# A selective-scan vision block with routed experts: the scan's tail without filling products, squares added on VectorE, an earlier table fetch

**Profile.** The page is one execution under the profiler, slowest core; times in us unless marked ns, Lnnn a source line. Parts: engine busy times, 40 slices in busy tenths (PEclk is TensorE's granted clock), DMA queues, the critical chain, the costliest instruction groups (busy, mean ns, idle before and its releaser), DMA issues.

```text
span 135.4 us, 2421 instructions
## 1 busy us (share of the span) xinstructions
PE 123.6 (91%) x888; PEld 93.3 (69%) x888; DVE 67.1 (50%) x234; ACT 55.6 (41%) x129; POOL 33.8 (25%) x49
## 2 busy tenths in 40 slices
PE   5969999998999999999968997999999999999940
PEld 2246766753744457869926744999899999999930
DVE  1278882468467967724695284736711332031130
ACT  4154444115347997942126239200444314432400
POOL 2000006740000900000000003775286533532050
PEclk9999999999999999999999999999999999999998
DMA  3999999999999999910001100247362211100010
GB/s 70 383 402 421 386 298 257 311 319 320 310 313 306 310 294 287 285 46 0 0 0 61 60 0 0 67 110 135 92 142 53 57 31 35 29 23 0 4 35 19
DMA packets 11831, 21.23 MB, mean 157 GB/s; under 512 B 1672, under 2 KB 7226, under 8 KB 11818
## 3 DMA queue, kind: packets, MB, share of 16 engines
q1 hardware_dynamic: 10522, 18.95, 45.0%
q0 software_dynamic: 1152, 1.93, 7.1%
q10 hardware_dynamic: 144, 0.17, 0.8%
HBM read 19.51 MB, written 1.97 MB: 159 GB/s over the span
## 4 chain that ended last, share of the span: by engine, by line
PE 78%; DVE 7%; DMA 5%; ACT 4%; issue 2%; POOL 1%; SPq 1%; DVEq 0%; POOLq 0%; ACTq 0%
PE ps L1325 12%; PE ps L1312 8%; PE ps L1080 8%; PE ps L1295 6%; PE ps L1150 5%; PE ps L1316 5%; DMA arena<-wtok_dram 5%; PE ps L1042 4%; PE ps L1276 4%; PE ps L1168 4%; PE ps L1223 3%; PE ps L1176 2%; PE ps L1191 2%; PE ps L1085 2%; PE ps L1215 2%; ACT arena L649 2%
## 5 line engine op out<-in xcount | busy, mean ns | idle before, releaser
L657 ACT ACTIVATE arena<-ps,b 128x128 f32<-128x128 f32 x48 | 13.3, 375 | 28.2 <-PE ps L1316 28.2
L466 POOL DMA_INDIRECT arena<-expert_rows,tok_u x8 | 7.8, 977 | 38.4 <-DVE tok_u L938 36.3
L1325 PE MATMUL ps<-w,arena 128*128 128x192 f32 x96 | 17.0, 328 | 0.0
L1011 DVE SCALAR_TENSOR_TENSOR arena<-ps,arena 128x192 f32<-128x192 f32 x8 | 3.3, 418 | 25.3 <-PE ps L1325 21.7
L1325 PEld LDWEIGHTS ps<-w,arena 128*128 128x128 f32 x96 | 15.4, 190 | 0.2
L736 DVE SCALAR_TENSOR_TENSOR arena<-arena,vec 128x192 f32<-128x192 f32 (+1 forms) x31 | 12.7, 418 | 3.2 <-ACT arena L539 2.4
L1080 PEld LDWEIGHTS ps<-arena 128*128 128x128 f32 (+1 forms) x64 | 10.3, 189 | 5.5 <-DVE arena L736 3.7
L1080 PE MATMUL ps<-arena 128*128 128x193 f32 (+1 forms) x64 | 12.2, 337 | 1.6 <-DVE arena L736 1.6
L1085 PE MATMUL ps<-ones,mean 128*128 128x512 f32 (+1 forms) x24 | 12.3, 628 | 1.4 <-POOL mean L425 1.4
L481 POOL DMA_INDIRECT out<-arena,tok_w x8 | 8.0, 1005 | 16.7 <-DVE arena L1011 15.8
L1312 PE MATMUL ps<-xr,w1a 128*128 128x128 f32 x96 | 12.0, 275 | 0.0
(11 more groups left out here) (189 smaller groups left out, 189.4 us busy)
## 6 DMA issues: line engine op xcount, KB each, us to landing
w<-w_dram SPq DMA_DIRECT2D x9, 576.0 KB, 12.8
w1a<-w1a_dram SPq DMA_DIRECT2D x9, 384.0 KB, 10.4
arena<-wtok_dram SPq DMA_DIRECT2D x7, 480.0 KB, 8.1
w1b<-w1b_dram SPq DMA_DIRECT2D x18, 96.0 KB, 11.0
arena<-xT_dram SPq DMA_DIRECT2D x3, 512.0 KB, 7.6
win<-win_dram SPq DMA_DIRECT2D x1, 676.5 KB, 14.3
token_base<-h SPq DMA_DIRECT2D x4, 96.5 KB, 3.2
expert_rows<-u SPq DMA_DIRECT2D x1, 384.0 KB, 2.6
```

Source lines behind the costliest of these rows:

```text
L657: last = act.activation(hT[:, j % 2, f * P:(f + 1) * P], ps[:, l1_bank(j, f), l1_cols(f)], ACT.Gelu, bias=bias[:, f:f + 1])
L1325: last = mm(ps[:, 4 + j % 2, 0:D], hT[:, j % 2, f * P:(f + 1) * P], w2[:, expert(j), f], start=(f == 0), stop=(f == FC - 1))
```

**Old kernel.**

| what | value |
|---|---|
| time, median of 3 runs | 137.13 us (137.02 to 138.62) |
| the profiled execution's own time | 137.34 us |
| its span in the trace | 135.4 us |
| mean granted TensorE clock | 0.995 of full speed |
| PE, DVE, ACT, POOL busy | 91%, 50%, 41%, 25% of the span |

**Task.**

```python
h = layernorm_and_project(shifted patches of x)          # 512 tokens of 192
u = _layernorm(h)
zxbcdt = u @ W_in.T                                      # z, xBC, dt
x, Bm, Cm = silu(causal_conv(xBC));  dt = softplus(dt + dt_bias);  A = -exp(A_log)
# scan over chunks of 64, which here is a whole image:
Y = einsum('bclhn,bcshn,bhcls,bcshp->bclhp', Cm, Bm, exp(segsum(A * dt)), x * dt)
y = Y + x * D_param                                      # the skip term
y = y * silu(z)                                          # the gate
y = y * rsqrt(mean(y * y, axis=-1) + 1e-5) * norm_w      # mean of squares over 384 channels
h = h + y @ W_out.T
xt = _layernorm(h)                                       # then the experts on xt:
p, routes = max and argmax of softmax(xt @ Ws + bs)      # 9 experts, expert 0 is common to all
o[e] = gelu(xt @ W1[e] + b1[e]) @ W2[e] + b2[e]
out = h + where(routes == 0, o[0], p * o[routes] + (1 - p) * o[0])
```

**Patch.** TensorE: `ssd` no longer begins with the dummies of `FILL`, the dummy after `ssd(3)` is gone, and the wait for the last decay stands behind `ssd(1)`. VectorE adds the three squared blocks of a half into the first (`add_squares`), so `y_sums` of a half is two products instead of six and waits for one semaphore. ScalarE squares the second half after the root of the first half's variance; VectorE gates the second half after the first variance, and some of its later steps change places. `fetch_table(ACT.Gelu)` follows the exponent.

```diff
@@ -62,7 +62,6 @@
 RANKS = 2 * P
 COUNTS = RANKS + TILES * NR
 TOKS = COUNTS + TILES * NR
-FILL = (0, 1, 1, 1)
 EPS = 1e-5
 
 
@@ -289,6 +288,7 @@
         y_ready = sem("y_ready")
         y_gated = sem("y_gated")
         y_squared = sem("y_squared")
+        squares_added = sem("squares_added")
         y_sums_ready = sem("y_sums_ready")
         out_projected = sem("out_projected")
 
@@ -611,13 +611,21 @@
             for c in range(DC):
                 silu_z(c)
             fetch_table(ACT.Sqrt)
-            for half in range(2):
+
+            def square_gated(half):
+
                 for c in range(DC):
                     act.wait_ge(y_gated, half * DC + c + 1)
                     act.activation(sq[:, c, HALF[half]], acc[:, c, HALF[half]], ACT.Square).then_inc(y_squared, 1)
-            for half in range(2):
-                act.wait_ge(var_ready, 2 + TILES + half)
-                root(PAIR[half], var[:, PAIR[half]])
+
+            square_gated(0)
+            act.wait_ge(var_ready, 2 + TILES)
+            root(PAIR[0], var[:, PAIR[0]])
+            square_gated(1)
+            act.wait_ge(var_ready, 4 + TILES)
+            root(PAIR[0], bna[:, PAIR[0], 1], bias=eps[:])
+            act.wait_ge(var_ready, 5 + TILES)
+            root(PAIR[1], var[:, PAIR[1]])
 
             def keep_turned2(half):
 
@@ -629,8 +637,6 @@
                 act.wait_ge(u2T_ready[half], 2)
                 act.activation(uT[KB:P, 1, HALF[half]], uT[0:KB, 1, HALF[half]], ACT.Copy).then_inc(u2T_doubled, 1)
 
-            act.wait_ge(var_ready, 5 + TILES)
-            root(PAIR[0], bna[:, PAIR[0], 1], bias=eps[:])
             keep_turned2(0)
             double_turned(0)
             act.wait_ge(var_ready, 7 + TILES)
@@ -642,6 +648,7 @@
             double_turned(1)
             act.wait_ge(logits_less_max, 1)
             act.activation(ex[:], lg[:], ACT.Exp).then_inc(exp_ready, 1)
+            fetch_table(ACT.Gelu)
 
             def hidden0(f):
 
@@ -843,6 +850,16 @@
                     dve.tensor_tensor(by_image(acc[:, c, HALF[half]]), y, by_image(zsT[:, c, HALF[half]]),
                                       ALU.mult).then_inc(y_gated, 1)
 
+            def add_squares(half):
+
+                for c in range(1, DC):
+                    dve.wait_ge(y_squared, half * DC + c + 1)
+                    ins = dve.tensor_tensor(sq[:, 0, HALF[half]], sq[:, 0, HALF[half]], sq[:, c, HALF[half]], ALU.add)
+                    if c < DC - 1:
+                        link(ins)
+                    else:
+                        ins.then_inc(squares_added, 1)
+
             def gated_variance(half):
 
                 dve.wait_ge(y_sums_ready, half + 1)
@@ -860,7 +877,6 @@
             mix(2)
             mix(3)
             gate(0)
-            gate(1)
 
             def mixed(i):
 
@@ -873,20 +889,23 @@
                 dve.wait_ge(u2_turned, half + 1)
                 dve.tensor_copy(uT[0:KB, 1, HALF[half]], ps[0:KB, TURN[1], HALF[0]]).then_inc(u2T_ready[half], 1)
 
+            add_squares(0)
             gated_variance(0)
+            gate(1)
             rsqrt(PAIR[0])
             mixed(0)
+            add_squares(1)
             mixed(1)
-            gated_variance(1)
             moments(0, TILES + 1)
             moments(1, TILES + 2)
             variances((0, 1))
+            gated_variance(1)
+            normalise((0, 1), u2_ready)
             rsqrt(PAIR[1])
             mixed(2)
-            normalise((0, 1), u2_ready)
+            keep_turned2(0)
             mixed(3)
             moments(2, TILES + 3)
-            keep_turned2(0)
             moments(3, TILES + 4)
             variances((2, 3))
             normalise((2, 3), u2_ready)
@@ -1193,8 +1212,6 @@
 
             def ssd(i):
 
-                for _ in range(FILL[i]):
-                    dummy(0, TOKENS // 2)
                 pe.wait_ge(M_ready, i + 1)
                 pe.wait_ge(xdt_ready, i + 1)
                 for n in range(NH):
@@ -1208,12 +1225,10 @@
 
             def y_sums(half):
 
-                for c in range(DC):
-                    pe.wait_ge(y_squared, half * DC + c + 1)
-                    for n in range(2):
-                        i = 2 * half + n
-                        last = mm(ps[:, SUMS[half], n:n + 1], sq[:, c, i * P:(i + 1) * P], ones[:, 0:1],
-                                  start=(c == 0 and n == 0), stop=(c == DC - 1), skip_group_check=True)
+                pe.wait_ge(squares_added, half + 1)
+                for n in range(2):
+                    i = 2 * half + n
+                    last = mm(ps[:, SUMS[half], n:n + 1], sq[:, 0, i * P:(i + 1) * P], ones[:, 0:1], start=True, stop=True)
                 last.then_inc(y_sums_ready, 1)
 
             def out_projection(i):
@@ -1244,13 +1259,12 @@
             pe.wait_ge(decay_ready, 3)
             skip_term(0)
             ssd(0)
+            ssd(1)
             pe.wait_ge(decay_ready, TILES)
-            ssd(1)
             pe.wait_ge(xdt_ready, TILES)
             skip_term(1)
             ssd(2)
             ssd(3)
-            keep_warm(1, 0)
             pe.wait_ge(wout_scaled, DC)
             y_sums(0)
             out_projection(0)
```

**Predicted.** TensorE was taken to bound the scan's tail and the experts' layers, with VectorE the longest chain between once the dummies go. 137.1 - 2.3 - 0.8 (Gelu table) = 134.0 us; predicted 134.1 us, range 133.3 to 135.6.

**After the run.** Run time went down by 2.8%.

| | before | after |
|---|---|---|
| time, median of 4 executions | 137.16 us (137.02 to 138.62) | 133.62 us (133.47 to 133.89) |
| the profiled execution's own time | 137.34 us | 133.75 us |
| its span in the trace | 135.4 us | 132.0 us |

The ratio of after to before is 0.9721, with a 95% interval of 0.9653 to 0.9789: faster by 2.8% by this ratio; the medians differ by 3.54 us, 2.6%. The interval is wide because single executions of the kernel before lie some 1.6 us above its others.

The account below looks back on a forecast made before the run.

Parts of the forecast that it names:

- dummies fill TensorE where it bounds the end: Scan's tail, seven microseconds: TensorE runs almost without a gap, and dummies hold 39.4% of the chain of waits, 2.76 us.
- the shorter sums save 1.6 us more of TensorE's time: Sums of squares, both halves: a third of the products, first half 1.23 to about 0.4 us, second saving as much.
- VectorE and ScalarE then release TensorE: Scan's tail: not all of 4.4 us stays; squares end no earlier than 58.66, then VectorE is the longest chain.
- The two adds of a half: VectorE behind the squares: about 0.35 us each, first sums at 59.1, first variance at 59.7 instead of 62.41.
- The stretch from the first variance to the last normalised row: VectorE's chain: 10.44 us before, now 12.2 - 0.8 us from 59.7, last row at 71.1, some 1.75 us earlier.
- 0.8 us of waiting was to go: VectorE, first variance to last normalised row: about 0.8 us of waiting for TensorE disappears.
- 1.78 us of work to come in: VectorE, same stretch: the second half's gate, 1.08 us, and its two adds, 0.7 us, now stand inside it.
- the end of the second turn of the normalised rows: Ahead of the experts' layers: TensorE gains 2.3 us in all by here, as six high products now end before the last row.
- 0.8 us of the Gelu table's 1.28 us comes back: Ahead of the experts' biases: early load fits ScalarE's idle time, but the third low product, waiting for slots, limits the gain.
- without dummies the granted clock may fall and undo the gain: Output projections and high products: gaps of 0.7 and 1.3 us halve TensorE's clock, some 4 us more, kernel 138 us.

**Why the prediction was right, and which of its terms were not.**

The time was forecast at 134.1 us, within 133.3 to 135.6, and measured at 133.62 us. The main cause of the gain is that the filling products left TensorE's stream: they took 2.76 us of the chain of waits, and taking them alone out of the kernel before, with only the Gelu table fetched early in both, brought it from 136.19 to 133.61 us, 2.58 us. The early Gelu table is the other part: alone it brought the kernel before from 137.16 us (137.37 us beside that run) to 136.19 us. Together the two give the change's time, 133.61 against 133.62 us, without its adds and its new order.

*That dummies fill TensorE where it bounds the end.* Right. In the scan's tail of before TensorE was busy all the time from 55 to 62 us, and 39.4% of the chain of waits in these seven microseconds were these products.

*That the shorter sums save 1.6 us more of TensorE's time.* Off in size, and no gain. The passes did become shorter, 0.59 us for the first half instead of 1.23 (about 0.4 was forecast), some 1.3 us for both halves, but the time did not follow. With the adds TensorE waits 1.36 us ahead of the first sums and 1.22 us ahead of the second; without the adds, with six products per half again and the order of the change kept, the kernel took 132.79 us, 0.83 us less. The new order, by itself, brings as much as the adds take: 133.61 us with the old order and 132.79 us with the new one, both without adds and dummies and with the early table. The prediction had no term for it. In the trace with the old order TensorE stands idle for 0.72 us ahead of the first turn of the normalised rows, and with the new one it does not. The adds in the old order were not tried. So a reader who credits the adds with the result credits the one part that costs.

*That VectorE and ScalarE then release TensorE.* Right: the chain of after goes from the root's table over the squares and the adds to the variance and the second gate. Two terms of that sum were off, in opposite directions. The two adds of a half were put at 0.35 us each, and took 0.44 us from one start to the next; so the first sums began at 59.38 and not at 59.1, and the first variance came at 60.00 and not at 59.7. The Trainium skill, "VectorE: DVE Perf Modes", in the section on the fixed latency of operands in SBUF, has (N + 151) / 0.96 ns for such an add in fp32, which gives an estimate of 424 ns for 256 columns; the trace agrees, with a median of 424 ns. The stretch from the first variance to the last normalised row was put at 11.4 us and took 10.61 us. In it 0.8 us of waiting was to go, and 1.78 us of work to come in. The stretch in the kernel before (window, its length, busy time and count of PE, PEld, DVE, ACT and POOL, granted clock, DMA share, GB/s):

```profile
62.41:72.85 10.44, 9.12 (x52) 7.68 (x52) 8.00 (x37) 3.28 (x8) 0.00 (x0) 1.00 0.00 0
```

The same stretch in the changed kernel:

```profile
60.00:70.61 10.61, 8.79 (x48) 7.28 (x47) 9.61 (x42) 4.36 (x11) 0.00 (x0) 1.00 0.00 0
```

VectorE's idle time fell from 2.44 us (10.44 less 8.00) to 1.00 us (10.61 less 9.61), by 1.44 us, and its busy time grew by 1.61 us. The two misses partly cancel, which is luck, and what is left, 0.5 us by the end of the second turn of the normalised rows (2.79 us against 2.3), is the whole difference between the forecast and 133.6 us.

*That 0.8 us of the Gelu table's 1.28 us comes back.* Right, and for the reason given. In the traces it is 0.76 us: the third low product of the experts' first layer stands behind the slots' products on TensorE, and in after the biases' products follow its end without a gap. Without the early fetch the changed kernel took 134.47 us, 0.85 us more. The Trainium skill, "ScalarE: Activation LUTs", section "What ACT_TABLE_LOAD costs", gives 1,283 ns for the load, which the trace shows to the nanosecond, and some 1,380 ns of draining beside it. This the trace doesn't bear out: in the kernel before, the load began at 80.28 and the first Gelu at 81.58, 1.30 us later, and the load of the root's table began at 56.25, 0.02 us behind the last silu.

*That without dummies the granted clock may fall and undo the gain.* It did not in the trace of after, which shows full clock through gaps of 1.36 and 1.22 us (0.7 and 1.3 were forecast). In one trace, of the kernel before without dummies and with the Gelu table late, it fell behind the table's wait instead, in the experts' layers, and cost 1.68 us there.

**What to carry to other kernels.**

Ask of a filling product what would stand in its place: 1.36 us of these 2.76 us would have been idle time once the adds were in, and all but 0.2 us was gain where they were not. Moving work off the busiest engine pays only if what comes in its place is not on the path to that engine's next product; here, counted from the scan's first tile, the shorter first sum started 1.2 us later than the long one of six products and ended 0.35 us later. And take such a change apart: two of its four parts carried the result, one gained 0.8 us and one lost it.

**What the runs showed of the hardware.**

In the kernel before without dummies, TensorE stood idle 0.75 us ahead of the biases' products (the Gelus they need were late with their table). Then, while it worked without a break, its granted clock was 0.70, 0.50, 0.50 and 0.59 of full speed in the four microseconds from 82 us; 0.50 is the lower of its two levels, 1.2 GHz. There 24 products took 5.78 us, where they took 4.10 us at 2.4 GHz in the trace of after. The traces of the kernel before and of the changed kernel with the late table show the same wait, 0.75 and 0.76 us long, and full clock behind it. So the wait is no sure trigger, and why the clock fell in one trace and not in the others stays open.

The longer gaps of the changed kernel, 1.36 and 1.22 us in the scan's tail, left the granted clock at 1.00.
